# A two-layer MetaFormer kernel: one shared-expert window placed behind the routed groups, and second-layer weights quantized during the groups

**Profiler page.** One profiled execution on the slowest core, in us unless ns is written; L12 is line 12 of the kernel. 1 busy time (PEld: TensorE's weight loads), 2 busy tenths in 40 slices (PEclk: granted clock), 3 DMA queues, 4 the chain that ended last, 5 costly groups with the idle time before them and its releaser, 6 DMA issues.

```text
span 1073.1 us, 16229 instructions
## 1 busy us (share of the span) xinstructions
PE 877.6 (82%) x6127; PEld 612.4 (57%) x6127; DVE 667.7 (62%) x1279; ACT 512.5 (48%) x657; POOL 207.8 (19%) x216
## 2 busy tenths in 40 slices
PE   5887999998999999999999999999992314625653
PEld 4434777775575676677667887777881312612212
DVE  6277458545546656656665666666542976766983
ACT  4523412234544545564456455556522996424651
POOL 5000010570011011012111111010111000546554
PEclk8899999999999999999999999999996555556665
DMA  9993005349466567657666777766555362024127
GB/s 332 355 370 142 1 1 197 147 176 310 145 195 197 186 181 212 213 173 224 203 203 201 235 239 243 241 216 205 179 195 155 118 204 104 1 89 147 40 72 202
DMA packets 136509, 194.41 MB, mean 181 GB/s; under 512 B 10108, under 2 KB 86012, under 8 KB 136173
## 3 DMA queue, kind: packets, MB, share of 16 engines
q1 hardware_dynamic: 124267, 162.95, 45.7%
q0 software_dynamic: 11184, 30.09, 10.5%
q10 hardware_dynamic: 978, 0.30, 0.1%
HBM read 145.63 MB, written 47.69 MB: 180 GB/s over the span
## 4 chain that ended last, share of the span: by engine, by line
PE 53%; DVE 18%; DMA 10%; ACT 8%; issue 7%; POOL 3%; SPq 1%; DVEq 0%; ACTq 0%; POOLq 0%
PE ps L1884 29%; PE ps L1894 14%; DMA xbs<-xs_rows 4%; ACT wbuf L826 3%; DVE wbuf L1292 3%; DMA area<-n_L_ffn_shared_up_w_dram 2%; PE ps L1904 2%; PE ps L1874 2%; PE ps L1806 2%; POOL xg_rows L691 1%; DMA area<-og_rows,back 1%; DMA acc_rows<-xbs,slot 1%; DVE hbuf L1272 1%; PE ps L1778 1%; POOL area L715 1%
## 5 line engine op out<-in xcount | busy, mean ns | idle before, releaser
L1884 PE MATMUL ps<-area,wbuf 128*128 128x256 f16 (+11 forms) x3840 | 439.2, 276 | 1.1 <-ACT area L816 1.1
L1884 PEld LDWEIGHTS ps<-area,wbuf 128*128 128x128 f16 x3840 | 372.9, 98 | 59.9 <-issue 3.4
L1292 DVE SCALAR_TENSOR_TENSOR wbuf<-area,wbuf 128x2048 f16<-128x2048 f32 x96 | 217.3, 2290 | 110.8 <-ACT wbuf L826 110.8
L1894 PE MATMUL ps<-wbuf,area 128*128 128x512 f16 (+5 forms) x960 | 211.7, 380 | 0.2
L826 ACT ACTIVATE wbuf<-area 128x2048 f16<-128x2048 f32 x96 | 179.9, 1905 | 0.0
L636 POOL DMA_INDIRECT acc_rows<-xbs,slot x40 | 64.8, 1619 | 509.9 <-DVE xbs L1325 346.2
L1894 PEld LDWEIGHTS ps<-wbuf,area 128*128 128x128 f16 (+5 forms) x960 | 98.6, 104 | 104.0 <-DVE area L1281 1.7
L1272 DVE SCALAR_TENSOR_TENSOR hbuf<-ps,sil 128x512 f32<-128x512 f32 (+11 forms) x112 | 60.6, 541 | 76.0 <-PE ps L1884 75.9
L797 ACT ACTIVATE sil<-ps 128x512 f32<-128x512 f32 (+11 forms) x112 | 53.0, 473 | 91.3 <-PE ps L1884 91.3
L804 ACT CAST area<-hbuf 128x512 f16<-128x512 f32 (+5 forms) x48 | 28.6, 595 | 123.2 <-DVE hbuf L1272 123.2
L807 ACT CAST area<-hbuf 128x304 f16<-128x304 f32 (+5 forms) x64 | 27.6, 431 | 99.1 <-DVE hbuf L1272 99.1
(11 more groups left out here) (354 smaller groups left out, 951.4 us busy)
## 6 DMA issues: line engine op xcount, KB each, us to landing
area<-_L_ffn_gate_up_proj_dram SPq DMA_DIRECT2D x128, 512.0 KB, 4.5
area<-in_L_ffn_down_proj_dram SPq DMA_DIRECT2D x32, 1024.0 KB, 7.3
xs_rows<-area SPq DMA_DIRECT2D x1, 17192.5 KB, 50.2
area<-in_L_ffn_Wg_dram SPq DMA_DIRECT2D x8, 1024.0 KB, 5.8
xbs<-xs_rows SPq DMA_DIRECT2D x24, 264.5 KB, 9.0
area<-in_L_ffn_Wd_dram SPq DMA_DIRECT2D x8, 512.0 KB, 6.6
acc_rows<-rtb POOLq DMA_DIRECT2D x1, 2304.0 KB, 14.6
wbuf<-in_x_dram SPq DMA_DIRECT2D x4, 512.0 KB, 5.9
```

Of the source, the lines that this page charges most:

```text
L1292: dve.scalar_tensor_tensor(out=wbuf[:, at, 1, c * CH:(c + 1) * CH], in0=stage[:, n % NSTG, :], scalar=WSCALE, in1=wbuf[:, at, 0, c * CH:(c ...
L1884: last = pe.matmul(to[:, j * n:(j + 1) * n], wbuf[:, par, wh, n0:n0 + P], xT(at, n)[:, xh * CC + k, :], start=first, stop=(k == CC - 1 and ...
L1894: last = pe.matmul(to[0:m, :], hT(n)[:, kk, hh, b0:b0 + m], wbuf[:, par, wh, n0:n0 + C], start=(kk == 0 and hh == 0 and wh == 0), stop=(kk ...
```

**Old kernel.**

| what | value |
|---|---|
| time, median of 3 | 1077.53 us (1069.5 to 1079.69) |
| the profiled execution | 1074.81 us, span 1073.1 us |
| TensorE matmul busy | 877.6 us (82%) |
| VectorE busy | 667.7 us (62%) |
| ScalarE busy | 512.5 us (48%) |
| GpSimd busy | 207.8 us (19%) |
| DMA | 194.41 MB, mean 181 GB/s |
| chain that ended last | PE 53%, DVE 18%, DMA 10%, ACT 8%, issue 7% |

**Computes.**

```python
...
    def _L0_ffn_ref(hidden_states, ln_weight, router_weight, gate_up_proj, down_proj, shared_gate_w, shared_up_w, shared_down_w):
        import jax, jax.numpy as jnp
        import numpy as np
        TOP_K = 4
        EPS = 1e-06

        def _rmsnorm(x, w):
            var = jnp.mean(x * x, axis=-1, keepdims=True)
            return x * jax.lax.rsqrt(var + EPS) * w
        B, S, H = hidden_states.shape
        E = router_weight.shape[1]
        x = _rmsnorm(hidden_states, ln_weight).reshape(-1, H)
        T = x.shape[0]
        logits = x @ router_weight
        probs = jax.nn.softmax(logits, axis=-1)
        top_vals, top_idx = jax.lax.top_k(probs, TOP_K)
        aff = jnp.zeros((T, E), x.dtype).at[jnp.arange(T)[:, None], top_idx].set(top_vals)
        gu = jnp.einsum('th,ehi->eti', x, gate_up_proj)
        gate, up = jnp.split(gu, 2, axis=-1)
        h = jax.nn.silu(gate) * up
        expert_out = jnp.einsum('eti,eih->eth', h, down_proj)
        routed = jnp.einsum('te,eth->th', aff, expert_out)
        sh = jax.nn.silu(x @ shared_gate_w) * (x @ shared_up_w)
        shared = sh @ shared_down_w
        return (routed + shared).reshape(B, S, H)

...
    def _L1_ffn_ref(x, Wg, Wd, Ng, Nd, sWg, sWd, sNg, sNd, gate_norm_w, W_gate, W_shared_gate):
        import jax, jax.numpy as jnp
        import numpy as np
        TOP_K = 2
        GATE_EPS = 1e-06
        BIT_EPS = 1e-08

        def _rmsnorm(x, w, eps):
            return x * jax.lax.rsqrt(jnp.mean(x * x, axis=-1, keepdims=True) + eps) * w

        def _ste(q, x):
            return x + jax.lax.stop_gradient(q - x)

        def _act_quant(x):
            s = 127.0 / jnp.clip(jnp.max(jnp.abs(x), axis=-1, keepdims=True), 1e-05)
            return jnp.clip(jnp.round(x * s), -128.0, 127.0) / s

        def _weight_quant(w):
            s = 1.0 / jnp.clip(jnp.mean(jnp.abs(w)), 1e-05)
            return jnp.clip(jnp.round(w * s), -1.0, 1.0) / s

        def _bitlinear(x, w, nw):
            xn = _rmsnorm(x, nw, BIT_EPS)
            xq = _ste(_act_quant(xn), xn)
            wq = _ste(_weight_quant(w), w)
            return xq @ wq

        def _mlp(x, wg, wd, ng, nd):
            y = _bitlinear(x, wg, ng)
            g, u = jnp.split(y, 2, axis=-1)
            return _bitlinear(jax.nn.silu(g) * u, wd, nd)
        B, S, H = x.shape
        T = B * S
        E = W_gate.shape[1]
        I = sWd.shape[0]
        xf = x.reshape(T, H)
        shared = _mlp(xf, sWg, sWd, sNg, sNd) * jax.nn.sigmoid(xf @ W_shared_gate)
        xn = _rmsnorm(xf, gate_norm_w, GATE_EPS)
        probs = jax.nn.softmax(xn @ W_gate, axis=-1)
        topw, topi = jax.lax.top_k(probs, TOP_K)
        expert_mask = jnp.zeros((T, E), xf.dtype).at[jnp.arange(T)[:, None], topi].set(topw)
        C = min(int(1.5 * I), T // E)
        mask = (expert_mask > 0).T
        pos = jnp.cumsum(mask, axis=1) - 1
        valid = mask & (pos < C)
        tok = jnp.arange(T)
        scat = jnp.where(valid, pos, C)
        dispatch = jnp.full((E, C + 1), T, jnp.int32).at[jnp.arange(E)[:, None], scat].set(jnp.where(valid, tok, T))[:, :C]
        xpad = jnp.concatenate([xf, jnp.zeros((1, H), xf.dtype)], axis=0)
        xg = xpad[dispatch]
        out = jax.vmap(_mlp)(xg, Wg, Wd, Ng, Nd)
        wpad = jnp.concatenate([expert_mask, jnp.zeros((1, E), xf.dtype)], axis=0)
        wslot = wpad[dispatch, jnp.arange(E)[:, None]]
        routed = jnp.zeros((T + 1, H), xf.dtype).at[dispatch.reshape(-1)].add((wslot[..., None] * out).reshape(-1, H))[:T]
        return (routed + shared).reshape(B, S, H)

...
    x = x + _L0_conv_ref(_ln_c(x), L0_conv_w1, L0_conv_b1, L0_conv_w2, L0_conv_b2, L0_conv_w3, L0_conv_b3, L0_conv_alpha)
    t = _to_tokens(x)
    t = t + _L0_ffn_ref(_ln_t(t), L0_ffn_ln_weight, L0_ffn_router_weight, L0_ffn_gate_up_proj, L0_ffn_down_proj, L0_ffn_shared_gate_w, L0_ffn_shared_up_w, L0_ffn_shared_down_w)
    x = _from_tokens(t, x)
    x = x + _L1_conv_ref(_ln_c(x), L1_conv_cfc_w, L1_conv_bn_w, L1_conv_bn_b)
    t = _to_tokens(x)
    t = t + _L1_ffn_ref(_ln_t(t), L1_ffn_Wg, L1_ffn_Wd, L1_ffn_Ng, L1_ffn_Nd, L1_ffn_sWg, L1_ffn_sWd, L1_ffn_sNg, L1_ffn_sNd, L1_ffn_gate_norm_w, L1_ffn_W_gate, L1_ffn_W_shared_gate)
    x = _from_tokens(t, x)
    return x
```

**Change tried.**

- The shared expert has three windows ahead of the groups and one behind them. Its weights are loaded and converted a second time for the late one; the late token rows are kept in memory and read back.
- Converted weights of the routed experts stand in a ring of 8 chunk slots instead of two buffers of 6. A slot is written again as soon as the matmuls that read it are done.
- In the last eight groups, layer 1's weights are loaded, summed (on VectorE), rounded and reduced to signs (on ScalarE) one matrix per group (two in the first), and stored to memory as bfloat16. They are read back after the late window.
- The routing steps are called in earlier quarters of windows 0 and 1; the running sums over the tiles are made in doubling steps, and one copy is dropped.
- The sums in memory are read and added during the late shared window.
- A last block of at most 32 rows is multiplied in four row strips of TensorE instead of two, with the strips added afterwards.
- The loop for rows over the fixed group sizes has semaphores of its own.

```diff
-    NSW = T // SWIN
+    NEARLY, NLATE = 3, 1
+    assert NEARLY + NLATE == T // SWIN
...
-    wide = [SWIN] * NSW + list(SIZES)
+    wide = [SWIN] * NEARLY + list(SIZES) + [SWIN] * NLATE
+    R0, R1 = NEARLY, NEARLY + E0
...
+        wq_dram = nc.dram_tensor("wq_rows", [(E1 + 1) * P, LW], BF16, kind="Internal").ap()
+        late_dram = nc.dram_tensor("late_rows", [NLATE * SWIN, XW // 2], I32, kind="Internal").ap()
...
-        wbuf = sb("wbuf", [P, 2, 2, EW], F16)
+        wbuf = sb("wbuf", [P, (NRING + 4) * CH], F32)
+        ring = wbuf[:, 0:NRING * CH].bitcast(F16).rearrange("p (s h n) -> p s h n", s=NRING, h=2)
+        xreg = wbuf[:, NRING * CH:(NRING + 4) * CH]
...
+        lraw = [xreg[:, j * LW:(j + 1) * LW] for j in range(2)]
+        lout = xreg[:, 2 * LW:2 * LW + LW // 2].bitcast(BF16)
+        v1 = wbuf[:, 4 * CH:4 * CH + TT * C].rearrange("p (t c) -> p t c", t=TT)
+        LX = 5
+        wq_x = xreg[:, 0:LX * LW // 2].bitcast(BF16).rearrange("p (m n) -> p m n", m=LX)
+        wq_s = area[:, 0:(E1 + 1 - LX) * LW // 2].bitcast(BF16).rearrange("p (m n) -> p m n", m=E1 + 1 - LX)
...
-        SUMS = [(0, 1), (1, 2), (2, 4), (4, 6), (6, 8)]
+        SUMS = [(0, 2), (2, 4), (4, 8)]
...
+        def parts_of(m):
+
+            return 4 if m <= P // 4 else 2 if m <= P // 2 else 1
...
+        def slot_of(w, c):
+
+            return (NPC * group(w) + c) % NRING
+
+        def slot_free(w, c):
+
+            g, was = divmod(NPC * group(w) + c - NRING, NPC)
+            v = R0 - 1 if g == 0 else R0 + g - 1
+            return (s_gu, 2 * (unit0[v] + (was + 1) * per_piece[v])) if was < 4 else (s_down, block0[v + 1])
+
+        def layer1_of(w):
+
+            return [] if not R0 + 8 <= w < R1 else [0, 1] if w == R0 + 8 else [w - R0 - 7]
...
+            def load_layer1(m):
+                if m >= 2:
+                    sp.wait_ge(s_wq, m - 1)
+                else:
+                    sp.wait_ge(s_rt, 1)
+                g, d = (sWg, sWd) if m == 0 else (Wg[m - 1], Wd[m - 1])
+                sp.dma_start(lraw[m % 2][:, 0:CC * C].rearrange("p (k n) -> p k n", k=CC),
+                             g.rearrange("(k p) n -> p k n", p=P)).then_inc(s_lw[m % 2], 16)
+                sp.dma_start(lraw[m % 2][:, CC * C:LW].rearrange("p (k n) -> p k n", n=C),
+                             d.rearrange("(k p) n -> p k n", p=P)).then_inc(s_lw[m % 2], 16)
+
+            def store_quantized(m):
+                sp.wait_ge(s_wq, m + 1)
+                sp.dma_start(wq_dram[m * P:(m + 1) * P, :], lout).then_inc(s_wst, 16)
+
+            for b in range(NLATE * SWIN // P):
+                i = R0 * (SWIN // P) + b
+                sp.wait_ge(s_xhi, i + 1)
+                sp.wait_ge(s_xlo, i + 1)
+                sp.dma_start(late_dram[b * P:(b + 1) * P, 0:C], xbs[:, i, 0:2 * C].bitcast(I32)).then_inc(s_late, 16)
             sp.wait_ge(s_ord, 1)
-            for w in range(NSW, NWIN):
-                r = w - NSW
-                e = sp.value_load(ordi[0:1, r:r + 1], min_val=0, max_val=E0 - 1)
+            for w in range(R0, R1 + 1):
+                if routed(w):
+                    r = w - R0
+                    e = sp.value_load(ordi[0:1, r:r + 1], min_val=0, max_val=E0 - 1)
                 for c in range(NPC):
-                    n = NPC * (r + 1) + c
+                    n = NPC * group(w) + c
+                    if c == 3 and layer1_of(w - 2) == [0, 1]:
+                        store_quantized(0)
+                    if c == 4 and len(layer1_of(w - 2)) == 1:
+                        store_quantized(layer1_of(w - 2)[0])
+                    if c == 5 and layer1_of(w - 2) == [0, 1]:
+                        store_quantized(1)
+                    if c == 3 and len(layer1_of(w - 1)) == 1:
+                        load_layer1(layer1_of(w - 1)[0])
                     if c == 5:
                         for b, (b0, m) in enumerate(blocks[w]):
-                            if r == 0:
+                            if w == R0:
                                 sp.wait_ge(s_scat, 16 * TT * K0)
+                                sp.wait_ge(s_late, 16 * NLATE * SWIN // P)
                             elif slot_before(w, b) is not None:
-                                sp.wait_ge(s_xtr, block0[NSW] + slot_before(w, b))
+                                sp.wait_ge(s_xtr, block0[R0] + slot_before(w, b))
                                 sp.wait_ge(s_slot, slot_before(w, b))
-                            sp.dma_start(xs[0:m, b, :].bitcast(I32),
-                                         xs_dram[BASES[r] + b0:BASES[r] + b0 + m, :]).then_inc(s_xsl[b], 16)
+                            if routed(w):
+                                sp.dma_start(xs[0:m, b, :].bitcast(I32),
+                                             xs_dram[BASES[r] + b0:BASES[r] + b0 + m, :]).then_inc(s_xsl[b], 16)
+                            else:
+                                sp.dma_start(xs[0:m, b, 0:2 * C].bitcast(I32), late_dram[b0:b0 + m, 0:C])\
+                                    .then_inc(s_xsl[b], 16)
                     if n - NSTG < NPC:
                         sp.wait_ge(s_cv0, n - NSTG + 1)
                     else:
                         sp.wait_ge(s_lo, n - NSTG - NPC + 1)
-                    load_chunk(stage[:, n % NSTG, :], s_stage[n % NSTG], e, c)
-
+                    if routed(w):
+                        load_chunk(stage[:, n % NSTG, :], s_stage[n % NSTG], e, c)
+                    else:
+                        load_shared(n, c)
+                    if c == 5 and len(layer1_of(w)) == 2:
+                        load_layer1(0)
+                        load_layer1(1)
+
+            store_quantized(E1)
...
-            for m in range(E1 + 1):
-                if m == 4:
-
-                    sp.wait_ge(s_vend, nov + 1)
-                    for j, (i0, i1) in enumerate(SUMS):
-                        sp.dma_start(gring[:, i0:i1, :], acc_dram[i0 * P:i1 * P, :].rearrange("(t p) n -> p t n", p=P))\
-                            .then_inc(s_stage[j], 16)
-                if m < 3:
...
+            sp.wait_ge(s_vend, 1)
+            sp.wait_ge(s_lo, (GROUPS - 1) * NPC)
+            for j, (i0, i1) in enumerate(SUMS):
+                sp.dma_start(gring[:, i0:i1, :], acc_dram[i0 * P:i1 * P, :].rearrange("(t p) n -> p t n", p=P))\
+                    .then_inc(s_acc[j], 16)
+            sp.wait_ge(s_wst, 16 * (E1 + 1))
+            sp.dma_start(wq_x, wq_dram[0:LX * P, :].rearrange("(m p) n -> p m n", p=P)).then_inc(s_wqr, 16)
+            sp.dma_start(wq_s, wq_dram[LX * P:(E1 + 1) * P, :].rearrange("(m p) n -> p m n", p=P)).then_inc(s_wqr, 16)
...
             def convert(w, c):
 
-                n = NPC * (w - NSW + 1) + c
-                if w == NSW:
+                n = NPC * group(w) + c
+                if n < NRING:
                     act.wait_ge(s_rt, 1)
                 else:
-                    act.wait_ge(s_down, block0[w - 1])
+                    act.wait_ge(*slot_free(w, c))
                 act.wait_ge(s_stage[n % NSTG], chunk_landed(n))
-                act.activation(wbuf[:, (w - NSW + 1) % 2, 0, c * CH:(c + 1) * CH], stage[:, n % NSTG, :], ACT.Copy,
+                act.activation(ring[:, slot_of(w, c), 0, :], stage[:, n % NSTG, :], ACT.Copy,
                                scale=WSCALE).then_inc(s_hi, 1)
+
+            def weight_round(m):
+                act.wait_ge(s_sw, m + 1)
+                act.activation(lraw[m % 2][:, 0:CC * C], lraw[m % 2][:, 0:CC * C], ACT.Identity, bias=magic[:, :],
+                               scale=sw[:, m, 0:1]).then_inc(s_mag, 1)
+                act.activation(lraw[m % 2][:, CC * C:LW], lraw[m % 2][:, CC * C:LW], ACT.Identity, bias=magic[:, :],
+                               scale=sw[:, m, 1:2]).then_inc(s_mag, 1)
+
+            def weight_sign(m):
+
+                act.wait_ge(s_mag, 2 * (m + 1))
+                if m >= 1:
+                    act.wait_ge(s_wst, 16 * m)
+                act.activation(lout, lraw[m % 2], ACT.Sign, bias=nmagic[:, :]).then_inc(s_wq, 1)
 
             def window(w, first):
 
@@ -835,22 +935,35 @@
                         if u == q * per_piece[w]:
                             first(2 * q + 1)
                         h_high(w, u)
-                    if w + 1 < NWIN and w + 1 != NSW and 1 <= q < len(blocks[w + 1]) + 1:
+                    if w + 1 < NWIN and w + 1 != R0 and 1 <= q < len(blocks[w + 1]) + 1:
                         rows_in(w + 1, q - 1)
-                    if NSW <= w + 1 < NWIN:
+                    if R0 <= w + 1 <= R1:
                         convert(w + 1, q)
-                if w + 1 == NSW:
-                    for b in range(len(blocks[NSW])):
-                        rows_in(NSW, b)
-                if NSW <= w + 1 < NWIN:
+                if w + 1 == R0:
+                    for b in range(len(blocks[R0])):
+                        rows_in(R0, b)
+                for j, m in enumerate(layer1_of(w)):
+                    if j == 0:
```

(183 more changed lines are left out.)

446 lines of the change are left out of this document (200 added, 246 removed).

**Outcome.** New time over old: 1.0618, so slower.

The changed kernel takes 1142.33 us (median of 4, 1139.32 to 1147.55) against 1076.88 us for the kernel before (median of 4, with one execution more than the 1077.53 us above); the ratio is 1.0618, with a 95% interval of 1.0576 to 1.066. It is slower by 65 us. The forecast was 1063 us, with 1042 to 1079 as the range.

The account below looks back on a forecast made before the run. The prediction took TensorE as the bound from about 115 to 811 us, with a chain behind in which it is mostly idle. Terms: -5 + 7.5 - 5 + 5 - 16 = -13.5, or about 1063 us, range 1042 to 1079.

Parts of the forecast that it names:

- the quantization in the last eight groups: Groups 9 to 16: 1.5 MB more loads, 0.8 MB more stores, 6 us of ScalarE, 3 us of VectorE per window: +5 us.
- The strongest way to end slower: Last eight groups: added traffic saturates the DMA engines, chunks land late, 4 us lost each, about 1090 us; chance of slower 0.14.
- The tail: Layer 1's tail: about 6 us before the gate sigmoid, 5 before the router's exponentials, nine 0.5 us scale computations go: -16 us.
- The start: Before the groups: routing ends and groups start about 7 us earlier, 2 taken back for a lower clock: net -5 us.
- The step that the front can't follow a window of 31.6 us: Before the groups: the row scatter, running to 240.4 us, keeps groups from moving up by the removed shared window's 31.6 us.
- The late window against the old drain: Behind the groups: a 31.6 us shared window and some 4 us for two tiles replace 28 us to the statistics' end: +7.5.
- Four row strips for the last block's products: In the routed groups: four narrow last blocks run as quarters instead of halves, estimated at -5 us.

**Why the prediction was wrong.**

**The main cause.** The step that failed is the one that gave the quantization in the last eight groups 5 us. Those groups went from 250.1 to 318.5 us, +68.4, and that is the whole of the slowdown. With ScalarE's rounding and sign, VectorE's sums, and the loads and stores of these weights cut for all but the first one or two of nine matrices, and everything else of the change kept, the ring of slots and the late window among it, the kernel took 1087.2 instead of 1142.3 us, against 1076.9 before: 55 of 65 us come from the quantization's work standing in the groups. The other 10 us are not assigned.

**How it costs.** I had weighed the added work as busy time against the room on each engine: 6 us of ScalarE, 3 us of VectorE and about a third more traffic in windows of 30 us. The sizes were right (6.1 us of ScalarE and 3.5 us of VectorE a matrix), and no engine is full: in the 318.5 us VectorE is busy 195 and ScalarE 186, and the DMA share is 0.70, against 0.69. What the work doesn't fit is the path of the next group's rows. Their load is issued in the same queue as those of the weights, behind a weight chunk whose stage slot becomes free only after ScalarE and VectorE have converted the chunk before. This path had no slack already. Before, in one window of 240 rows (TensorE, then the load queue):

```profile
656.52 10.01 PE L1884 MATMUL ps<-area,wbuf 128*128 128x240 f16 x96
667.35 0.62 PE L1874 MATMUL ps<-ident,xbs 128*128 128x128 f16 x8 [0.82 <-DMA xbs<-xs_rows]
```

```profile
658.00 0.37 SPq L473 DMA_DIRECT2D area<-in_L_ffn_down_proj_dram  x1
658.47 0.92 SPq L504 DMA_DIRECT2D xbs<-xs_rows  x2
```

The rows left 2.0 us into the window, landed 8.8 us later, and TensorE already waited 0.8 us for them. With the change they leave 6.0 us into the window and land after some 11 us. TensorE waits 11.0 us in the tenth group, where two matrices stand ahead, and 6.6 to 7.4 in each of the six behind it. Over the eight groups its waits for rows went from 5.6 to 53.1 us (+47.5). Behind each of these pauses the granted clock is 0.50 at first, and 48 matmuls take, in one window, 7.25 instead of 5.08 us; behind the waits of 0.8 to 1.5 us before, such a row of matmuls kept its 5.08. Over the eight groups TensorE is busy 18.5 us longer, about 16 of it by the clock (estimated from the seven windows), the rest for 36 small matmuls more. Waits and busy time make 66.0 of the 68.4 us. With the row load alone put ahead in the queue, in every group but the first, and all work kept, the kernel took 1105.2 us: 37 of the 65 us hang on the place of that load, and 32.5 us came off in the last eight groups.

The Trainium skill says (DMA: Bandwidth & Descriptors, "Two DMAs through the same engine are not ordered") that within one queue of one DMA engine the descriptors start in order. The traces agree: with ScalarE's work gone the rows were issued earlier but landed 13.1 us after issue, behind 4.3 MB issued in the 7 us before them; put ahead of the second-layer loads and stores they landed after 5.9 us.

**The strongest way to end slower** that I named was that the added traffic saturates the DMA engines, 4 us a group, 1090 us (its own terms, with a start no earlier, add up to about 1096). The place was right and the mechanism only in part: cutting the second-layer loads alone gave 6 us (1135.9 us, one run), cutting ScalarE's rounding and sign alone 1 us (1140.9 us, one run), both together 23 us (1118.9 us). In the last eight groups these cuts took off 11, none and 22 us. Time of issue and bytes ahead each hold the rows back, and a cut in one leaves the other. When the rows come early, part of what is left is VectorE: its sums, 3.5 us a group, delay the hidden values, and cutting them as well gave 1096.7 us and took 11 us more off these groups (286.0 to 274.7). The 24.6 us that are left to the 250.1 of before are not assigned. Issuing TensorE's total of these sums a quarter later, with the rows early and the sums kept, gave nothing (1107.6 us).

**The tail.** This step failed too. I gave -16 us for taking rounding, sign and scales out of layer 1's tail; the stretch behind the statistics went from 233.9 to 232.6 us, -1.3. ScalarE was busy 68 us less there, and almost none of it was on the path. Before, ScalarE had loaded the sigmoid's table when VectorE's last step for its input was just ending:

```profile
901.36 1.28 ACT L931 ACT_TABLE_LOAD   x1
902.65 0.22 ACT L931 ACTIVATE zg<-zg 128x16 f32<-128x16 f32 x1
```

```profile
902.40 0.17 DVE L1542 TENSOR_TENSOR zg<-zg,bn_s 128x16 f32<-128x16 f32 x1
```

I had read the chain of waits, which showed ScalarE's lines there, as if their removal shortened it by their length; VectorE's chain beside it was as long. The same at the router: its input was ready at 932.5, when ScalarE's sign ended. The 3.3 us that came off up to the gate are about what the seven scale computations of 0.5 us there took in VectorE's chain. From the gate to the end of the router's ranking the two kernels take 37.7 and 37.1 us: GpSimd no longer waits for the last sign and now weights its rows while VectorE normalizes, so the two delay each other there instead of in the ranking. Layer 1's experts and the combination then took 2.4 us longer, which no run assigns.

**The start.** I expected the groups to begin 7 us earlier, less 2 for the clock; they began 2.0 us earlier. Routing ended at 191.0 instead of 194.3, since its last step of 6 us still comes with the fourth quarter of window 1. The scatter's last operation ended at 238.3 instead of 240.4. TensorE had already waited 3.05 us for the mask in window 0. The step that the front can't follow a window of 31.6 us held: TensorE waited 20.3 us for the first rows.

**What held.** The late window against the old drain: +8.9, forecast +7.5. Four row strips for the last block's products: 1.47 instead of 2.76 us in four groups, 5.2 us, forecast 5.

**What to carry to other kernels.**

Room on an engine is not room on a path: before work is put into a steady loop, find the transfer that lands last in it and its slack (here 0.8 us of waiting already), and follow what is added in front of its issue, in the converting engines and in its own queue. Issue the small load that the next step needs ahead of the large ones that wait for buffers. And a line in the chain of waits is worth at most its lead over the next longest chain beside it.

**What the hardware showed.**

VectorE's normalization of eight tiles (128x512 float32, one input from SBUF) took 3.74 us before, with GpSimd idle, and 8.49 us after, with GpSimd multiplying tiles from 991.13 on; one of the eight takes 0.54 us at the median before and 1.48 after. In turn, three operations of the router's ranking that took 1.65, 1.63 and 1.63 us beside GpSimd before take 0.69 each now. VectorE and GpSimd after:

```profile
990.44 8.49 DVE L1696 TENSOR_SCALAR wbuf<-res,agg,rs 128x512 f32<-128x512 f32 x8
```

```profile
991.13 7.06 POOL L758 TENSOR_TENSOR area<-wbuf,area 128x512 f32<-128x512 f32 x5 [4.74 <-DVE wbuf L1696]
```

Before:

```profile
925.48 3.74 DVE L1570 TENSOR_SCALAR wbuf<-res,agg,rs 128x512 f32<-128x512 f32 x8
...
936.96 1.63 DVE L1597 TENSOR_TENSOR wbuf<-wbuf 128x512 f32<-128x512 f32 x1
```

The Trainium skill (SBUF — State Buffer, "SBUF: two separate sides") says that VectorE and GpSimd have a pair of ports in common. A GpSimd operation, or a VectorE operation in a mode that uses both of its port pairs, takes it for the whole instruction; so does one with two inputs in SBUF against a GpSimd operation that reads SBUF. The traces agree in that the two delay each other: VectorE's eight operations take 4.75 us longer beside GpSimd, and each of GpSimd's five takes 1.44 us at the median (1.26 before). That one holds the other off for a whole instruction is not shown here.
